# Adaptive attention and mixture-of-experts kernel: the sums' transposes half a step later, and the zero fill of the row buffer moved to the sync engine

**Profiler page.** One profiled execution on the slowest core, in us unless ns is written; L12 is line 12 of the kernel. 1 busy time (PEld: TensorE's weight loads), 2 busy tenths in 40 slices (PEclk: granted clock), 3 DMA queues, 4 the chain that ended last, 5 costly groups with the idle time before them and its releaser, 6 DMA issues.

```text
span 2106.2 us, 41068 instructions
## 1 busy us (share of the span) xinstructions
PE 1954.1 (93%) x12780; PEld 1530.1 (73%) x12781; DVE 1117.4 (53%) x2302; ACT 927.1 (44%) x2036; POOL 366.6 (17%) x459
## 2 busy tenths in 40 slices
PE   1799999899998999999969999998999899999998
PEld 0465656588887998888746665666888798988876
DVE  0577778643334445634538777785333335464354
ACT  0787878631212334421129888885222123343110
POOL 0322222032000001102222222210600000011121
PEclk6899999999999999999989999999999999999999
DMA  9200000123002334512240000002401034353123
GB/s 283 68 7 8 12 8 2 50 113 117 15 28 96 116 116 162 191 50 71 87 154 12 7 8 8 7 2 76 175 28 42 29 102 147 127 193 120 42 70 130
DMA packets 87991, 162.16 MB, mean 77 GB/s; under 512 B 6649, under 2 KB 38393, under 8 KB 87794
## 3 DMA queue, kind: packets, MB, share of 16 engines
q1 hardware_dynamic: 41954, 75.17, 10.7%
q0 software_dynamic: 20640, 71.71, 10.2%
q10 hardware_dynamic: 25200, 12.85, 2.2%
HBM read 102.55 MB, written 57.15 MB: 76 GB/s over the span
## 4 chain that ended last, share of the span: by engine, by line
PE 82%; issue 6%; ACT 4%; DVE 4%; ACTq 2%; DMA 1%; DVEq 1%; POOL 0%; SPq 0%; POOLq 0%
PE bank L544 8%; PE bank L595 8%; PE bank L597 8%; PE bank L596 7%; PE bank L531 5%; PE bank L757 5%; PE bank L759 4%; PE bank L758 4%; PE bank L561 4%; PE bank L612 4%; PE bank L614 4%; PE bank L613 4%; PE bank L507 3%; PE bank L776 2%; PE bank L778 2%
## 5 line engine op out<-in xcount | busy, mean ns | idle before, releaser
L1062 DVE CUSTOM_DVE_ANT_0 lneg<-bank,bias 128x512 f32<-128x512 f32 x512 | 325.4, 685 | 142.1 <-PE bank L531 130.3
L856 ACT ACTIVATE probs<-lneg,nmax 128x512 f32<-128x512 f32 x512 | 364.8, 719 | 59.8 <-PE bank L544 38.3
L544 PEld LDWEIGHTS bank<-ident,probs 128*128 128x128 f32 x2048 | 223.3, 142 | 103.5 <-issue 75.7
L544 PE MATMUL bank<-ident,probs 128*128 128x128 f32 x2048 | 284.3, 282 | 1.6 <-DVE pT L1070 1.4
L595 PE MATMUL bank<-xt_hi,gu_hi 128*128 128x512 f32 x704 | 277.8, 395 | 0.0
L597 PE MATMUL bank<-xt_hi,gu_lo 128*128 128x512 f32 x704 | 276.3, 392 | 0.0
L596 PE MATMUL bank<-xt_lo,gu_hi 128*128 128x512 f32 x704 | 273.8, 389 | 0.0
L892 ACT ACTIVATE hid<-bank 128x512 f32<-128x512 f32 x88 | 52.7, 599 | 499.3 <-PE bank L597 483.9
L1110 DVE TENSOR_TENSOR hid<-bank,hid 128x512 f32<-128x512 f32 x88 | 60.9, 692 | 322.1 <-PE bank L597 306.0
L757 PE MATMUL bank<-gu_hi,xe_hi 128*128 128x352 f32 x584 | 195.3, 334 | 18.9 <-issue 16.1
L1070 DVE COPY pT<-bank 128x512 f32<-128x512 f32 x256 | 164.6, 685 | 59.4 <-PE bank L544 59.4
(11 more groups left out here) (161 smaller groups left out, 3213.3 us busy)
## 6 DMA issues: line engine op xcount, KB each, us to landing
raw_gu<-in_L_ffn_We_gate_up POOLq DMA_DIRECT2D x28, 704.0 KB, 6.0
xin<-rows SPq DMA_DIRECT2D x75, 256.0 KB, 2.6
rows<-ye SPq DMA_DIRECT2D x73, 256.0 KB, 2.0
rows<-zeros ACTq DMA_DIRECT2D x7, 1792.0 KB, 15.5
acc<-in_x SPq DMA_DIRECT2D x9, 1024.0 KB, 9.5
out<-acc SPq DMA_DIRECT2D x8, 1024.0 KB, 4.3
raw_dn<-in_L_ffn_We_down POOLq DMA_DIRECT2D x14, 512.0 KB, 4.4
raw_gu<-in_L_ffn_Ws_gate_up SPq DMA_DIRECT2D x8, 768.0 KB, 5.4
```

Source lines behind the costliest of these rows:

```text
L544: last = nc.tensor.transpose(T_BANK[r % 2][:, k * P:(k + 1) * P], probs[:, r, k * P:(k + 1) * P], ident[:, :])
L856: nc.scalar.activation(probs[:, r, :], lneg[:, r, :], ACT.Exp, bias=nmax[:, n:n + 1], scale=-1.0, accum_out=rsum[:, n:n + 1]).then_inc(e_d ...
L1062: nc.vector.tensor_tensor_reduce(out=lneg[:, r, :], in0=S_BANK[r][:, :], in1=bias[:, s % TC, :], scale=-1.0, scalar=BIG, op0=ALU.add, op1= ...
```

**Timings so far.**

- median of 3 runs: 2105.3 us (2102.43 to 2108.15)
- profiled execution: its own time, its span: 2107.8 us, 2106.2 us
- TensorE, VectorE, ScalarE, GpSimd busy: 93%, 53%, 44%, 17%
- 76 to 569 us (first attention and after): TensorE, VectorE, ScalarE busy: 473.0, 317.9, 323.4 us of 493
- 1100 to 1440 us (second attention): TensorE, VectorE, ScalarE busy: 323.0, 259.5, 286.1 us of 340
- 11 to 55 us: TensorE busy, granted clock, DMA rate: 3.8 us of 44, 0.60, 316 GB/s
- `rows<-zeros`, 7 issues of 1792.0 KB: 15.5 us median from issue to landing
- exponential of one 128x512 tile (L856), mean: 719 ns
- copy of half the values (L842), median of 32: 591 ns

**Reference program.**

```python
def cond(x, mask, Wq, Wo):                    # attention, 8 heads of 32; queries, keys and values are the same qh
    q = transpose(x, (0, 2, 1)) @ Wq.T
    qh = q.reshape(B, T, 8, 32).transpose(0, 2, 1, 3)
    logits = (scale * qh @ qh^T * cmask + (1 - cmask) * NEG) * rmask
    ctx = softmax(logits) @ qh
    return transpose(merge_heads(ctx) @ Wo.T, (0, 2, 1))

def ffn(h):                                   # rows of 512 (T is the hidden size); 4096 rows
    probs = softmax(h @ W_router.T)           # 8 experts, top 2
    shared = (silu(h @ Wg) * (h @ Wu)) @ Wd * sigmoid(h @ W_sgate.T)        # inner size 1408
    sparse = sum over the two chosen experts of prob * (silu(h @ Weg) * (h @ Weu)) @ Wed   # inner size 352
    return shared + sparse
```

**Change tried.** The number of fills is named `ZFILLS = BH - 1`, which is 7 as before. The transposes of the second sums of a batch, until now in the second half of step 5, are in the first half of step 6; the next batch's two groups of value transposes come in the second half of step 6 and in the first half of step 7; ScalarE's copies follow. SyncE first stores a tensor of zeros to DRAM (`zeros_d`), and then, in each of the 7 turns of its loop over the batches, issues one fill from it; since this loop stands in the loop of halves, `rows` is filled in both halves. The target of a fill is now described as rows of 512 elements and not of pieces of 128.

```diff
-    ZFILLS = 7
+    ZFILLS = BH - 1
...
-        rows_z = rows.rearrange("(i p s) (a t) -> p i (s a) t", i=ZFILLS, p=P, t=P)
+        zeros_d = nc.dram_tensor("zeros_d", [P, T], F32, kind="Internal").ap()
+        rows_z = rows.rearrange("(i p s) t -> p i s t", i=ZFILLS, p=P)
...
             load_x(0, 0)
+            sp.wait_ge(zero_z, 1)
+            sp.dma_start(zeros_d.rearrange("p (a t) -> p a t", t=P), zeros[:, :].unsqueeze(1).to_broadcast([P, T // P, P])).then_inc(zero_d, 16)
             with sp.Fori(0, HALVES) as half:
                 load_mask(half * BH)
...
                     sp.wait_ge(qs_done, 1 + DC * (half * BH + i + 1))
                     sp.sem_inc(passed[3], 1)
                     load_mask(half * BH + i + 1)
-
+                    sp.dma_start(rows_z[:, bass.ds(i, 1), :, :].rearrange("p i a t -> p (i a) t"),
+                                 zeros_d.unsqueeze(1).to_broadcast([P, ZTILES, T])).then_inc(zero_in, 16)
+
+                sp.wait_ge(zero_d, 16)
                 with sp.Fori(0, BH - 1) as i:
                     moves(i)
...
-                pool.wait_ge(zero_in, 16 * ZFILLS)
+                pool.wait_ge(zero_in, 16 * ZFILLS * (half + 1))
...
 # tensor, step_of, first half of the step
-                    if at == 6 and ahead_:
-                        pe.wait_ge(rr_ok, 1 + UPB * (before_b + 1) + 1)
-                        values(next_b, 0)
+                    if at == 6 and main:
+                        if behind:
+                            pe.wait_ge(xlo_ok, 1 + DC * (before_b + 1))
+                        elif ahead_:
+                            pe.wait_ge(qT_done, 1 + DC * (next_b + 1))
+                        sums_transposed(m, s - 2 - TC)
+                    if at == 7 and ahead_:
+                        values(next_b, 1)
...
 # tensor, step_of, second half of the step
-                    if at == 5 and main:
-                        if behind:
-                            pe.wait_ge(xlo_ok, 1 + DC * (before_b + 1))
-                        else:
-                            pe.wait_ge(qT_done, 1 + DC * (next_b + 1))
-                        sums_transposed(m, s - 1 - TC)
                     if at == 6 and ahead_:
-                        values(next_b, 1)
+                        pe.wait_ge(rr_ok, 1 + UPB * (before_b + 1) + 1)
+                        values(next_b, 0)
...
 # scalar
-            act.wait_ge(zero_z, 1)
-            for i in range(ZFILLS):
-                act.dma_start(rows_z[:, i:i + 1, :, :].rearrange("p i a t -> p (i a) t"),
-                              zeros[:, :].unsqueeze(1).to_broadcast([P, ZTILES * T // P, P])).then_inc(zero_in, 16)
...
-                    if at == 6 and main:
-                        sums_out(m, s - 2 - TC)
                     if at == 7 and ahead_:
-                        values_out(next_b, 1 - j, 1)
+                        values_out(next_b, 1 - j, 0)
...
-                    if at == 6 and ahead_:
-                        values_out(next_b, 1 - j, 0)
+                    if at == 6 and main:
+                        sums_out(m, s - 2 - TC)
+                    if at == 7 and ahead_:
+                        values_out(next_b, 1 - j, 1)
```

More of the change, by code:

```diff
@@ L201, in adaln_ffn @@
                                                     sem("first_z"))
+        zero_d = sem("zero_d")
         xr_mm, xr_ok, place_mm = sem("xr_mm"), sem("xr_ok"), sem("place_mm")
```

**After the run.** Change in run time: -1.7%.

The changed kernel takes 2071.15 us in the median of 4 runs (2069.65 to 2072.11); the kernel before, timed beside it, 2106.73 us (2102.43 to 2108.49). The ratio is 0.9833, with a 95% interval of 0.9816 to 0.9851: 35.6 us less, where 44.8 were forecast, and 2.2 us above the range.

A forecast was written before the change was run, and what follows sets the result against it. It took ScalarE's queue of fills to bound the start and a nearly full TensorE to bound attention: 40.3 - 1.5 + 6 = 44.8 us off 2105.3 gives 2060.5 us, range 2051 to 2069.

The forecast's parts named there:

- The order: In attention, sums' transposes half a step later and scores between the value groups: 6 us net saved.
- The start: Before the first scores: TensorE's 40.3 us wait comes off almost whole, less 1.5 us for a later mask.
- The wait of 40.3 us: At the start TensorE, first projection done, waits for ScalarE's first copy of the queries; 40.3 us come off almost whole.
- The delay of the mask: At the start the store of zeros precedes the mask GpSimd needs for scaled queries: 1 to 2 us given back.
- The fills in attention: SyncE issues one fill per batch where nothing waits for it, DMA engines at 0 to 2 tenths: no cost.
- the strongest rival: In attention the new order saves 6 us but 14 fills cost them again; fills alone about 2077 us; no chance given.
- the first wait: TensorE's wait for the previous batch's low half before the sums' transposes, 11.7 us in 14 places, should be over.
- The two waits to be saved: TensorE's waits in attention for the low half, 11.7 us, and the copy of values, 5.0 us: up to 16.7 us.
- ScalarE's crowded last step: In a batch's last step two extra 0.59 us copies, formerly one, hold up TensorE some tenths in each of 16 batches.
- The strongest way to the other side: ScalarE's last step holds TensorE about 3 us in 16 batches, neither wait saved: about 2114 us; chance of slower 0.015.

**Why the prediction was right at the start and wrong in attention.**

Forecast were 44.8 us less, 2060.5 us with a range of 2051 to 2069; measured were 35.6 us less, 2071.15 us. Steps 0 to 7 below are the eight parts of attention of one batch; `lneg` is VectorE's pass over the scores of one of the four heads of a step, and `nmax` the maximum that it leaves. The low half (`xt_lo`) is what VectorE gets by subtracting ScalarE's rounded copy from the output of the batch before.

**The main cause.** The kernel became 35.6 us faster because ScalarE no longer issues the seven fills ahead of its first copy of the queries. With this part of the change alone it takes 2068.73 us against 2106.81 before, 38.1 us less; with the other part alone, the new order of sums and values, it takes 2112.45 us, 5.6 us more. The order gives nothing back: it costs 5.6 us by itself, and 2.4 us on top of the moved fill, which is not clear of noise.

**The start: 38.8 us forecast (40.3 of wait less 1.5 for the mask), 38.7 us in the trace, but by other terms.** The first scores start at 27.14 us instead of 65.87. The wait of 40.3 us could not fall to zero, for the second projection shares its PSUM bank with the first and has to wait for the copy: 2.1 us remain. The wait's beginning also came 1.3 us later, as the small input transfer that TensorE needs first landed later; the same was seen in the kernel with the order alone, where its queue had no store of zeros, so I do not put it down to the change. That makes 40.3 - 2.1 - 1.3 = 36.9 us. Then 1.8 us came that I had not counted: the second projection took 3.78 us before, behind 40 us of idle TensorE, and 1.98 us after, behind 2.1 us of it. The granted clock of 57 to 59 us was 0.50 before (1.2 GHz), that of 20 to 22 us after was 1.00 (2.4 GHz). The Trainium skill, TensorE: Matmul & The Clock Gate, What's actually happening, says that the default state of the clock is throttled and activity releases it; these two traces agree, but the 1.8 us are not sure to come: in the profiled execution of a kernel with the moved fill, the old order and one subtraction of VectorE put later, the same projection took 3.78 us behind the same 2.1 us of idle time; in those of the three other kernels with the moved fill, the changed one among them, it took 1.98. So it is luck that forecast and trace agree to 0.1 us: the 3.4 us that the forecast had not taken off were made up by the 1.8 us that it had not counted and the 1.5 us that it had charged for nothing. The delay of the mask that I charged with 1.5 us did not come: GpSimd first used it at 14.29 us, before the change at 14.51.

**The fills in attention cost nothing that shows.** I had called them free, and nothing in the traces speaks against it: one goes out in each of seven batches of a half and lands in 9.2 us, and no engine is seen waiting for one. (The 15.5 us were not those of seven together, as I had written: the seven were issued from 11.1 to 48.0 us and each landed within 20.4.) That their traffic takes back what the order saves was the strongest rival, and the kernel with the fill alone, at 38.1 us less, rules it out.

**The order: 6 us less forecast, 2.4 us more measured.** The step that failed is "half a step later the first wait should be over ... up to 16.7 us", with ScalarE as what takes it back. I counted a wait of TensorE as time on the path, without asking when TensorE's next piece of work could have begun. The scores of the next step go into PSUM banks that VectorE's fourth `lneg` has to read first, and VectorE takes it up only after the subtraction for the low half, for which it idles 1.64 us. Those scores could start hardly sooner without the sums' transposes ahead of them: step 5, from scores to scores, fell by 0.17 us. So the transposes had been free (0.9 us of wait and 0.6 us of work inside a wait that was there anyway), and taking them out turned the time into a wait of 1.27 us for VectorE: TensorE's wait for `nmax` rose from 7.2 to 25.2 us. The two waits to be saved and this one came to 23.9 us together before, and to 28.9 after (25.2 for `nmax`, 3.7 for ScalarE at the value transposes). The sums' transposes moved on to step 6 and pushed one group of value transposes into step 7, where TensorE had no slack: steps 5, 6 and 7 went from 6.33, 5.26 and 3.95 us to 6.16, 5.21 and 4.38, together 0.2 us longer in a batch. That the cause is VectorE's queue was shown by moving only that subtraction behind the fourth logits in the changed kernel: step 5 fell from 6.16 to 4.82 us and the kernel to 2062.47 us, 8.7 us below 2071.15 (one of its four executions took 2071.41; the profiled one is 6.7 us shorter). With the old order of sums and values the same edit gave 2072.06 us against 2068.73, 3.3 us more. The Trainium skill, Perfetto Trace Analysis, Tensor Engine Instruction, says that ScalarE, VectorE and GpSimd are "strict FIFO"; the trace agrees, as the `lneg` whose scores had long been made stood 1.64 us and one subtraction long behind another instruction.

**ScalarE's crowded last step** was the wrong suspect. TensorE's waits for ScalarE at the value transposes fell from 5.0 us to 2.3 us for the sums' copy and 1.4 us for the values', and the 0.43 us by which step 7 grew came with 0.60 us of value transposes on TensorE itself.

**The strongest way to the other side** (ScalarE holding TensorE for about 3 us a batch) did not come: in the changed kernel the new wait for ScalarE's copy of the sums is 0.2 us at most, in 14 places, and its copies `pT` were waited for twice, 0.8 us at most. With the new order alone the latter made 3.9 us in 4 places, all behind a turn of the loop over the batches.

**What stays open.** The order costs 2.4 us beside the moved fill and 5.6 us beside the old one, and steps 5 to 7 account for about 3 us in 16 batches. The difference lies partly in the turns of TensorE's loop over the batches, told below, which differ from kernel to kernel and were not tried by themselves.

**What to carry to other kernels.**

An issue of a transfer takes time on the engine's own queue, here 42.5 us for six: if one engine has many pieces to write before its first real work, give them to an engine that waits anyway, and read the gain as the start of the first work, before against after. Before a wait of the full engine is counted as a gain, look at what its next instruction waits for: a wait is only worth what remains after the second longest of the waits at that place, and small work put into a forced wait is free where it stands. When a result for later (here the low half) sits ahead of one that the next step needs in an in-order queue, it sets the pace of that step; moving the one instruction was worth 6.7 us in the trace and 8.7 us in the median, but only together with the order that no longer needed its result first.

**What the runs showed of the hardware that I had not expected.**

The issue of one fill of 1,792 KB took ScalarE's queue 6.18 us in the median from a tile in SBUF in pieces of 128 elements, and SyncE's queue 0.59 us from DRAM in rows of 512 elements:

```profile
L902 ACTq DMA_DIRECT2D rows<-zeros x7: 677/6176/12106, 11.1 to 48.0; - x7
```

```profile
L287 SPq DMA_DIRECT2D rows<-zeros_d x14: 583/588/993, 25.0 to 1288.2; - x14
```

(Tile views: smallest, median and largest ns.) Before, the fills overlapped, as each was issued before the one ahead had landed, and the DMA engines moved 316 GB/s from 11 to 55 us; the first issue took 0.68 us, so a full queue is as likely a cause as the size of the pieces. The engine, the source, the pieces and the crowding changed together, and none was tried alone.

The two turns of TensorE's loop over the batches in each attention show a wait in which the profile names no releaser (the `issue` lines): 4 waits of up to 2.9 us, 10.7 us in total before, and 2 waits of up to 3.8 us, 6.5 us in total after. The change of order left the first of each pair of turns without a wait and made the second longer. It was not forecast, and I can't say what sets it.

The granted clock in the profile and the time of the matmuls do not always go together. The second projection took 3.78 us in the kernel with the new order alone, where the granted clock of 57 to 59 us reads 1.00, as it did in the kernel before, where it reads 0.50. No run shows which of the two is the better guide.
